# Adapter expert and up projection folded into one matrix per batch, selection on VectorE, softplus on ScalarE, new instruction order

**Profile.** The page is one execution under the profiler, slowest core; times in us unless marked ns, Lnnn a source line. Parts: engine busy times, 40 slices in busy tenths (PEclk is TensorE's granted clock), DMA queues, the critical chain, the costliest instruction groups (busy, mean ns, idle before and its releaser), DMA issues.

```text
span 122.0 us, 3388 instructions; the slowest of 8 cores (121.4 to 122.0 us)
## 1 busy us (share of the span) xinstructions
PE 114.5 (94%) x1224; PEld 103.1 (84%) x1226; DVE 93.8 (77%) x325; ACT 68.3 (56%) x177; POOL 57.8 (47%) x73
## 2 busy tenths in 40 slices
PE   6999999999997999999999999999899999999950
PEld 6898979899996999999998899998588698997720
DVE  0379699979698765479777999989999977582883
ACT  4065164976556167569851666844474577825530
POOL 3024992101000008999999246991785683010131
PEclk9999999999999999999999999999999999999996
DMA  0799799995768991000000000000000000000011
GB/s 0 201 252 241 233 225 326 275 304 213 275 207 271 269 329 51 0 0 0 5 0 3 0 5 0 0 0 8 0 0 5 0 3 5 0 0 5 0 43 43
DMA packets 10160, 11.59 MB, mean 95 GB/s; under 512 B 1360, under 2 KB 6800, under 8 KB 10016
## 3 DMA queue, kind: packets, MB, share of 16 engines
q1 hardware_dynamic: 10000, 11.34, 31.2%
q10 hardware_dynamic: 144, 0.03, 0.1%
HBM read 11.11 MB, written 0.26 MB: 93 GB/s over the span
## 4 chain that ended last, share of the span: by engine, by line
PE 77%; DVE 13%; issue 4%; ACT 2%; POOL 2%; POOLq 0%; DVEq 0%
PE bank L1090 21%; PE bank L958 5%; PE bank L1076 5%; PE bank L1190 5%; PE bank L1078 4%; PE bank L1077 4%; PE bank L1259 3%; PE bank L1204 3%; PE bank L1270 2%; PE bank L1180 2%; PE bank L1138 2%; PE bank L942 2%; PE bank L1159 1%; PE bank L1160 1%; PE bank L1296 1%
## 5 line engine op out<-in xcount | busy, mean ns | idle before, releaser
L866 ACT ACTIVATE hid<-bank,cols 128x128 f32<-128x128 f32 (+1 forms) x96 | 30.5, 409 | 23.3 <-PE bank L1078 18.0
L1090 PE MATMUL bank<-w_in,hid 128*128 128x128 f32 x256 | 32.1, 277 | 0.7 <-DVE x L649 0.7
L1090 PEld LDWEIGHTS bank<-w_in,hid 128*128 128x128 f32 x256 | 30.1, 192 | 1.4 <-issue 1.1
L384 POOL TENSOR_TENSOR rstd<-var_eps,minus_half 128x1 f32<-128x1 f32 (+1 forms) x17 | 10.3, 609 | 38.9 <-DVE var_eps L529 27.1
L402 POOL TENSOR_TENSOR bias<-bias,mask_f 128x512 f32<-128x512 f32 x16 | 19.9, 1277 | 0.0
L428 POOL TENSOR_TENSOR w_in<-w_in,mx 128x512 f32<-128x512 f32 x16 | 16.4, 1042 | 4.5 <-DVE mx L741 4.5
L1076 PE MATMUL bank<-hs_hi,w_parts 128*128 128x128 bf16 (+1 forms) x86 | 18.1, 238 | 0.0
L1078 PE MATMUL bank<-hs_lo,w_parts 128*128 128x128 bf16 (+1 forms) x86 | 18.1, 238 | 0.0
L1077 PE MATMUL bank<-hs_hi,w_parts 128*128 128x128 bf16 (+1 forms) x86 | 18.1, 238 | 0.0
L888 ACT ACTIVATE pT<-bank 128x512 f32<-128x512 f32 x16 | 9.5, 599 | 6.6 <-PE bank L1190 5.6
L649 DVE SCALAR_TENSOR_TENSOR x<-bank,gate,x 128x128 f32<-128x128 f32 x32 | 10.4, 345 | 2.0 <-PE bank L1090 0.7
(11 more groups left out here) (224 smaller groups left out, 221.6 us busy)
## 6 DMA issues: line engine op xcount, KB each, us to landing
w_in<-in_w SPq DMA_DIRECT2D x7, 512.0 KB, 9.5
mats<-in_later_mats SPq DMA_DIRECT2D x1, 1552.0 KB, 15.4
w_in<-in_w SPq DMA_DIRECT2D x2, 256.0 KB, 5.6
x<-in_x SPq DMA_DIRECT2D x2, 128.0 KB, 6.7
rows<-in_rows SPq DMA_DIRECT2D x1, 256.0 KB, 9.2
out<-w_parts SPq DMA_DIRECT2D x4, 64.0 KB, 1.5
mats<-in_style_mats SPq DMA_DIRECT2D x1, 224.0 KB, 3.9
mats<-in_first_mats SPq DMA_DIRECT2D x1, 164.0 KB, 4.0
```

The source lines that it names most:

```text
L384: pool.tensor_tensor(rstd[k][:, at], var_eps[k][:, at], minus_half[:, at], ALU.pow).then_inc(s[f"rstd{k}"], 1)
L866: last = act.activation(hid[:, m % HID_RING, at], banks[HIDDEN[m % 2]][:, at], ACT.Relu, bias=col("exp_b1", e * FC + PER_BANK[t] * p + c))
L1090: last = pe.matmul(tiles_of(Y, t, e % TOGETHER[t] * N[t])[:, b, :], hid[:, m % HID_RING, c0:c0 + S], w_in[:, 1, e, c * D:(c + 1) * D], sta ...
```

**Starting point.**

- median of 3 runs: 123.89 us (123.81 to 124.83)
- profiled execution: own time, and span of its slowest core: 123.78 us, 122.0 us
- TensorE matmul busy: 114.5 us, 94%
- VectorE busy: 93.8 us, 77%
- ScalarE busy: 68.3 us, 56%
- GpSimd busy: 57.8 us, 47%
- chain that ended last: TensorE 77%, VectorE 13%, issue 4%, ScalarE 2%, GpSimd 2%

**Reference program.**

```python
# layer 0, D = 128, E = 8, FF = 512
se = subj_emb[subject_ids]
hyp = relu(se @ hyp_w1 + hyp_b1) @ hyp_w2 + hyp_b2
sty = relu(hyp @ sty_w1 + sty_b1) @ sty_w2 + sty_b2
gamma, beta = split(sty, 2, axis=-1)
gamma = softplus(gamma) + 1e-08
h = h_norm * gamma[:, None, :] + beta[:, None, :]
...
hid = relu(einsum('nd,edf->nef', h_flat, exp_w1) + exp_b1)
eout = einsum('nef,efd->ned', hid, exp_w2) + exp_b2
y = einsum('ned,ne->nd', eout, combine)        # top 2 of 8, combined
# layer 3, A = 32, 16 adapters
hidden = gelu(einsum('bsd,ad->bsa', hidden_states, down_W) + down_b)
valid = (domain_id >= 0) & (domain_id < 16)
expert_out = einsum('bsa,boa->bso', hidden, expert_W[idx]) + expert_b[idx]
hidden = where(valid, expert_out, hidden) + domain_emb[idx]
x = einsum('bsa,da->bsd', hidden, up_W) + up_b + residual
return layernorm(x) * ln_gamma + ln_beta
```

**Change tried.**

- The adapter's weights are chosen on VectorE: for each batch a product with a mask over the 16 adapters and a sum over them (adapter), and the same for the biases (adapter_bias). The matmuls that did this are gone. The choice itself needs a layout of the weights that the host prepares, and their load stands later in the queue.
- fold multiplies the chosen expert matrix, with its bias as one more column, by the up projection on TensorE, once for each batch; ScalarE copies the result. up then uses it directly, and the expert matmul and its bias stage on ScalarE are gone.
- The exponential of softplus moves from GpSimd (a power) to ScalarE, for all four batches at once.
- Five additions into PSUM that began with a matmul by the identity (xb for four batches, x4 for one) begin with a transposition.
- All four lists have a new order, and ScalarE loads its tables at other places.

```diff
-        adapter.2 adapter.3 first.0.0.0 warm.15 first.0.0.1 logits.0 first.0.1.0 second.0.0 norm0.1 first.0.1.1 first.0.2.0 norm0.2 gateT.0
...
-        down.0 down.1 ffn1.3 expert.0 expert.1 x2T.3 x3T.2 up.0 up.1 ffn2.3 down.2 down.3 expert.2 expert.3 up.2 x4.3 up.3""",
...
+        first.0.0.0 first.0.0.1 logits.0 first.0.1.0 first.0.1.1 second.0.0 norm0.1 first.0.2.0 first.0.2.1 norm0.2 gateT.0 second.0.1 bias2.0
...
+        values.11 probsT.12 fold ctx.2 probsT.13 xb.2 xb.1 x2.1 cxT.2 probsT.14 probsT.15 x2.2 values.12 values.13 values.14 values.15 ffb.3 norm3.0
+        xb.3 norm3.1 ctx.3 ffn1.0 cxT.3 norm3.2 ffn1.1 x2.3 ffn1.2 ffn2.0 ffn2.1 norm3.3 ffn2.2 x3T.0 x3T.1 ffn1.3 down.0 down.1 x3T.2 up.0 up.1
+        x2T.3 ffn2.3 down.2 down.3 up.2 x4.3 up.3""",
...
-        embed tables.0 joined split.0 split.1 softplus ln.0 ln.1 first.0.0.0 first.0.0.1 split.2 gates.0 first.0.1.0 first.0.1.1 split.3 split.4
...
+        embed joined split.0 split.1 softplus first.0.0.0 first.0.0.1 split.2 split.3 gates.0 first.0.1.0 first.0.1.1 first.0.2.0 first.0.2.1
...
+        first.0.7.0 first.0.7.1 first.1.0.0 gates.2 tables.0 angles first.1.1.0 first.1.2.0 first.1.3.0 tables.1 first.1.4.0 first.1.5.0 first.1.6.0
...
-        squares ids2.0 ids stats0.0 angles.0 angles.1 hyper1 norm0.0 ids2.1 style1 stats1.0 split.0 split.1 softplus.0 slope.0 style.0 low.0
...
-        weigh.0.1 slope.1 bias2.0 style.1 stats1.2 weigh.0.2 slope.2 low.1 style.2 split.5 weigh.0.3 low.2 split.6 split.7 adapter weigh.0.4 mask
...
+        ids stats0.0 angles.0 ids2.0 squares norm0.0 hyper1 ids2.1 style1 stats1.0 double split.0 softplus slope.0 style.0 low.0 split.1 stats0.1
...
+        angles.2 angles.3 split.5 weigh.0.2 gates1.1 low.1 gates2.1 stats1.2 weigh.0.3 split.6 split.7 slope.2 style.2 gateT.1 weigh.0.4 adapter.0
+        adapter.1 weigh.0.5 mask adapter.2 weigh.0.6 bias2.1 gates1.2 gates2.2 weigh.0.7 gateT.2 products.0 adapter.3 mix.0 weigh.1.0 weigh.1.1
+        low.2 step.0 stats2.0 weigh.1.2 weigh.1.3 norm2.0 selectors ada cond_x.0 ff_split.0 weigh.1.4 weigh.1.5 ff_split.1 bias2.2 low_qk.0.0
+        low_qk.0.1 adapter_bias weigh.1.6 weigh.1.7 sel.0.0 sel.0.1 vee.0 products.1 add.0 add.1 max.0 weigh.2.0 weigh.2.1 mix.1 max.1 add.2 add.3
...
-        pads.1 root0.0 root1.0 softplus.0 softplus.1 constants.0 constants.1 constants.2 adapter pads.0 root0.1 root0.2 root1.1 root1.2 products.0
...
+        pads.1 constants.0 constants.1 root0.0 root1.0 pads.0 root0.1 adapter root0.2 root1.1 root1.2 mask.0 mask.1 products.0 mask.2 mask.3 mask.4
...
-            def softplus(k):
-                at = (group(0), slice(SIZES[0], B))[k]
-                pool.wait_ge(s["gam_abs"], 1)
-                pool.tensor_tensor(sp[:, 2, at], one_e[:, at], sp[:, 1, at], ALU.pow).then_inc(s["gam_exp"], 1)
...
                     dve.wait_ge(s["in_cols"], 16)
-                    dve.tensor_scalar(invalid[:, :], valid[0:A, 0, :], -1.0, 1.0, ALU.mult, ALU.add)
-                    chain(dve.tensor_scalar(onehot[:, 1, :], idf[:, 2, :], col("row"), None, ALU.is_equal))
-                    dve.tensor_tensor(onehot_v[:, :], onehot[0:ED, 1, :], valid[0:ED, 0, :], ALU.mult).then_inc(s["ids2"], 1)
+                    dve.tensor_scalar(invalid[:, :], valid[0:A, 0, :], -1.0, 1.0, ALU.mult, ALU.add).then_inc(s["ids2"], 1)
+                    c0 = COLS["count"][0]
+                    chain(dve.tensor_tensor(picks[:, 1, :, :], cols[0:A, c0:c0 + ED].unsqueeze(1).to_broadcast([A, B, ED]),
+                                            idf[0:A, 2, :].unsqueeze(2).to_broadcast([A, B, ED]), ALU.is_equal))
+                    dve.tensor_tensor(picks[:, 0, :, :], picks[:, 1, :, :], valid[0:A, 0, :].unsqueeze(2).to_broadcast([A, B, ED]), ALU.mult).then_inc(s["picks"], 1)
...
-            def adapter():
-                dve.wait_ge(s["wsel_mm"], 1)
-                dve.tensor_copy(esel[:, :], banks[ADAPT][0:A, ESEL:ESEL + B]).then_inc(s["esel"], 1)
+            def adapter(b):
+                dve.wait_ge(s["picks"], 1)
+                dve.wait_ge(s["in_expert"], 16)
+                dve.wait_ge(s["tail_pad"], 1)
+                if b > 1:
+                    dve.wait_ge(s["chosen_w"], b - 1)
+                chain(dve.tensor_tensor(chosen_w[:, b % 2, :, :], expert_w[:, :, :], picks[:, 0, b, :].unsqueeze(1).to_broadcast([A, A, ED]), ALU.mult))
+                dve.tensor_reduce(wsel[0:A, b, 0:A], chosen_w[:, b % 2, :, :], AX_X, ALU.add).then_inc(s["chosen_w"], 1)
+            def adapter_bias():
+                dve.wait_ge(s["picks"], 1)
+                dve.wait_ge(s["tail_pad"], 1)
+                dve.memset(wsel[A:A + 1, :, A:A + 1], 1.0)
+                dve.wait_ge(s["in_mats"], 16)
+                for k, name in enumerate(("expert_b", "domain_emb")):
+                    last = dve.tensor_tensor(picked[:, k, :, :], picks[:, k, :, :], mat(name, p=A).unsqueeze(1).to_broadcast([A, B, ED]), ALU.mult)
+                chain(last)
+                chain(dve.tensor_tensor(picked[:, 0, :, :], picked[:, 0, :, :], picked[:, 1, :, :], ALU.add))
+                dve.tensor_reduce(wsel[0:A, :, A:A + 1].rearrange("o b i -> o (b i)"), picked[:, 0, :, :], AX_X, ALU.add)
                 dve.wait_ge(s["wtmp"], 1)
-                dve.wait_ge(s["tail_pad"], 1)
-                for r in range(4):
-                    part = banks[ADAPT][A * r:A * (r + 1), 128:128 + A].rearrange("p (i b) -> p b i", b=B)
-                    last = dve.tensor_tensor(wsel[0:A, :, r:A:4], part, wtmp[:, :, r:A:4], ALU.add)
-                last.then_inc(s["wsel"], 1)
+                dve.wait_ge(s["chosen_w"], B)
+                dve.tensor_tensor(wsel[0:A, :, 0:A], wsel[0:A, :, 0:A], wtmp[:, :, :], ALU.add).then_inc(s["wsel"], 1)
             def hyper1():
...
-            def softplus(k):
-                at = (group(0), slice(SIZES[0], B))[k]
-                dve.wait_ge(s["gam_ln"], k + 1)
+            def softplus():
+                dve.wait_ge(s["gam_ln"], 1)
                 dve.wait_ge(s["bet"], 1)
-                dve.scalar_tensor_tensor(gamT[:, at], sp[:, 3, at], 1e-8, sp[:, 0, at], ALU.add, ALU.add).then_inc(s["gam"], 1)
+                dve.scalar_tensor_tensor(gamT[:, :], sp[:, 3, :], 1e-8, sp[:, 0, :], ALU.add, ALU.add).then_inc(s["gam"], 1)
...
-                act.preload_act_table_set(("natural_log_exp_and_others", "gelu_and_others")[k])
+                act.preload_act_table_set(("silu_and_others", "natural_log_exp_and_others", "gelu_and_others")[k])
             def softplus():
                 act.wait_ge(s["sty2"], 1)
                 act.activation(sp[:, 1, :], banks[HYPER][:, 4 * B:5 * B], ACT.Abs, bias=col("gamma_b")).then_inc(s["gam_abs"], 1)
                 act.activation(sp[:, 0, :], banks[HYPER][:, 4 * B:5 * B], ACT.Relu, bias=col("gamma_b"))
+                act.wait_ge(s["gam_abs"], 1)
+                act.activation(sp[:, 2, :], sp[:, 1, :], ACT.Exp, scale=-1.0).then_inc(s["gam_exp"], 1)
                 act.activation(betT[:, :], banks[HYPER][:, 5 * B:6 * B], ACT.Identity, bias=col("beta_b")).then_inc(s["bet"], 1)
-            def logarithm(k):
-                at = (group(0), slice(SIZES[0], B))[k]
-                act.wait_ge(s["gam_exp"], k + 1)
-                act.activation(sp[:, 3, at], sp[:, 2, at], ACT.Ln, bias=1.0).then_inc(s["gam_ln"], 1)
+                act.wait_ge(s["gam_exp"], 1)
...
                 act.activation(hd[0:A, b, :], banks[TAIL[b]][0:A, 0:S], ACT.Gelu, bias=col("down_b")[0:A]).then_inc(s["hd"], 1)
-            def expert(b):
-                act.wait_ge(s["exp_mm"], b + 1)
-                act.wait_ge(s["esel"], 1)
-                act.wait_ge(s["pool_const"], 5)
-                act.activation(h3[0:A, b, :], banks[TAIL[b]][0:A, 0:S], ACT.Identity, bias=esel[:, b:b + 1]).then_inc(s["h3"], 1)
+            def fold():
+                act.wait_ge(s["fold_mm"], 1)
+                act.activation(up_sel[:, :, :].rearrange("p b d -> p (b d)"), banks[FOLD][:, :], ACT.Copy).then_inc(s["up_sel"], 1)
             act.dma_start(cols[:, :], x_in["cols"]).then_inc(s["in_cols"], 16)
-            act.preload_act_table_set("silu_and_others")
...
-            def adapter(i):
-                pe.wait_ge(s["ids2"], 1)
-                pe.wait_ge(s["in_expert"], 16)
-                pe.wait_ge(s["in_mats"], 16)
-                if i == 0:
-                    pe.matmul(banks[ADAPT][0:A, ESEL:ESEL + B], mat("expert_b", p=ED), onehot_v[:, :], start=True, stop=False)
-                    pe.matmul(banks[ADAPT][0:A, ESEL:ESEL + B], mat("domain_emb", p=ED), onehot[0:ED, 1, :], start=False, stop=True)
-                for o in range(A // ADAPT_PARTS * i, A // ADAPT_PARTS * (i + 1), 4):
-                    last = pe.matmul(banks[ADAPT][:, 128 + o:128 + o + B], expert_w[:, o:o + 4, :].rearrange("e o a -> e (o a)"), onehot_v[:, :], start=True, stop=True)
-                if i == ADAPT_PARTS - 1:
-                    last.then_inc(s["wsel_mm"], 1)
...
```

(46 more changed lines are left out.)

113 lines of the change are left out of this document (54 added, 59 removed).

**After the run.** Run time went down by 1.4%.

The changed kernel takes 122.20 us (122.03 to 122.24, 4 runs) against 123.86 us before (123.81 to 124.83): the ratio is 0.9858, 95% interval 0.9822 to 0.9894. The profiled execution took 122.24 us, its slowest core 120.3 us; the medians of the two dies are 119.6 and 119.9 us, against 121.6 and 121.6 before. A run in which one die was clocked lower and took longer than the other, or which lay over 1.5% above the fastest of its kernel, is left out of the ratios.

The account below looks back on a forecast made before the run. TensorE, busy for 94% of the span, was taken as the bound, with serial chains at the start and tail. 123.9 - 1.0 - 0.9 - 0.4 + 0.5 = 122.1 us, with gaps filled 121.9 us; range 120.4 to 123.7.

Parts of the forecast that it names:

- The start, forecast 1.0 us earlier: First layer's style: exponential on ScalarE behind Abs and no adapter matmuls ahead let the experts begin about 1.0 us earlier.
- The other half of the reason: Before the experts: the first expert matmul starts only when twelve last adapter passes (13.67 us, 1.50 us) are done.
- TensorE's work and the tail, forecast 0.9 + 0.4 us: TensorE's matmuls and transpositions: about 0.9 us net saved; ScalarE copies between two matmuls in the tail: 0.4 us more.
- The expert matmuls and their copies: In the tail: four expert matmuls cost 1.4 us; the last batch's uncovered wait for ScalarE copies adds 0.4 us.
- The step that was mis-sized: Fold on TensorE: adds four full-size matmuls, about 1.1 us, earlier than the tail but in a dense stretch.
- The five additions: On TensorE: five additions become transpositions, 0.15 us against 0.27 us each, 0.6 us saved in all.
- VectorE, forecast 0.5 us against: VectorE's added work, spread over several experts, falls mostly beside TensorE's work; 0.5 us put down for it.
- the price of the selections: On VectorE: four multiplications and four reductions of 512 elements a partition, 8 x 0.68 = 5.4 us.
- fill a little of the remaining gaps: New order of the lists may fill some remaining gaps, taking the forecast from 122.1 to 121.9 us.
- The forecast's way to end slower: Experts: VectorE's 5.4 us hold up accumulation; 4 us showing against 2.3 us gains gives 125.6 us; slower by over 1%: 0.09.

**Why the prediction was right, and where it wasn't.**

The forecast was 121.9 us, and 122.2 us were measured. The main cause of the gain is two serial stretches that became shorter, the start by 1.16 us and the tail by 1.4 us in the trace, and each is shown by a run that undoes it. Against them stand 0.5 us that the experts' stretch became longer and 0.4 us at the very end. That the sum came out within 0.3 us is in part luck, as several of its terms were wrong in ways that cancel.

- **The start, forecast 1.0 us earlier: right in size, half wrong in its reason.** The experts' first complete product starts 1.16 us earlier (15.85 to 14.69 us). Before, the power of the softplus stood on GpSimd behind rstd, which ended at 12.03 us, and slope began at 13.21 us; now rstd ends at 12.03 us again and slope begins at 12.06 us. With the exponential as a power on GpSimd again, for all four batches in one instruction, and TensorE kept busy meanwhile, the kernel took 123.56 us, 1.2 to 1.4 us more. The other half of the reason, that the adapter matmuls ahead of the first expert held it up, is wrong: they held its first matmul for about 0.3 us and ended at 15.17 us, and TensorE still waited until 15.85 us for VectorE's hs_lo. The Trainium skill, page "ScalarE: Activation LUTs", section "Table sets: the hidden batching unit", says that exp and ln lie in one table set, so that both take one table load. The trace agrees: with this set loaded first, Exp and Ln stand 0.25 us apart (11.07 and 11.32 us) with no load between them.
- **TensorE's work and the tail, forecast 0.9 + 0.4 us: sizes off, in both directions.** The expert matmuls and their copies were priced at 1.4 + 0.4 = 1.8 us. Without the fold the way from the first ffn1 matmul to the last up is 1.7 or 1.9 us longer, by the place of the last ffn1, so this was about right. The step that was mis-sized is the fold: its four matmuls take 1.1 us of busy time and were counted in full, but the stretch in which they stand is shorter without them by only 0.5 us on the slowest core and 0.2 to 0.3 us on the other seven. On core 0, against the kernel without the fold, TensorE is 0.6 us behind just after it and 0.2 us behind 2 us later; the profile names no wait in which the rest went. With the fold undone and the expert matmuls back in the tail the kernel took 123.90 us, 1.4 to 1.7 us more. The five additions were priced at 0.6 us; begun by matmuls again they cost 0.4 us (122.60 us). At the very end 0.4 us were lost, where three of the four output stores became ready together and were issued one behind the other in 1.29 us; the forecast had no such term. The new order of VectorE's list made them meet.
- **VectorE, forecast 0.5 us against: the net came out so, the price of the selections was nearly double.** Between the first complete expert product and the last accumulation 0.52 us of the early start are lost. The selections cost 6.5 us of VectorE's time in place of the 5.4 us forecast, because the fourth product took 1.79 us in place of 0.67 while GpSimd added the mask to its biases. The Trainium skill, page "SBUF — State Buffer", section "Who interferes with whom", says that a VectorE instruction with two SBUF inputs contends with a GpSimd instruction that reads SBUF, and that one of the two blocks. The trace agrees, with those 1.79 us. Both runs with the selection back on TensorE (123.15 and 124.96 us) lost the clock at the start. In their traces, at full clock, the first and the last accumulation lie 59.75 us apart, against 60.66 us in the changed kernel and 60.27 us in the kernel before. So the selections cost 0.9 us there, and about 0.5 us of that the new order gives back.
- **The order was taken for a small help, and it is a condition.** The forecast let it "fill a little of the remaining gaps". The same operations in the old order took 127.51 us, 5.3 us more. In the trace 3.2 us of that lie between the first and the last accumulation, because VectorE's list held up the accumulations: TensorE was busy for 6.51 us between 32 and 40 us, against 8.00 us in the new order. Another 2 us lie behind them, in attention and the tail, and with the fold but the old order the tail is only 0.3 us shorter than in the kernel before. The forecast's way to end slower, 125.6 us with 4 us of the selections showing, is what happens without the new order: that stretch is then 3.6 us longer than in the kernel before. What the new order brings on the old operations no run shows.
- **The parts don't add up singly.** Undoing the softplus costs 1.2 to 1.4 us, undoing the fold 1.4 to 1.7 us and undoing the additions 0.4 us, together 3.0 to 3.5 us against a gain of 1.7 us. Known on the other side are the selections (0.9 us), the stores (0.4 us), and 0.3 us because the power for all four batches ends that much later than the first of the two powers before. The order has a share in several of these, and no run divides it.

**What to carry to other kernels.**

Look for the serial stretches at the two ends: there a hand-over between engines was paid nearly in full here, while matmuls added to the stretch in the middle showed only in part (0.2 to 0.5 us of 1.1). When work moves to another engine, its list has to be ordered anew with it: the same instructions in the old order were 5.3 us slower. Look at the last instructions of a new order too: a store that becomes ready together with others waits for them. When a wait ahead of TensorE gets longer or its filling narrower, look at the granted clock of each core before reading the time.

**What was not expected of the hardware.**

- **The clock and a short wait.** After 2.2 us without a matmul ahead of the first expert, and 0.4 us more behind its first part, one core was granted 0.61 of the clock from 16 to 24 us and another 1.00, in the same execution and behind the same two waits; their spans were 123.6 and 120.9 us. The clock fell on six of the eight cores. Filled with 34 short matmuls, the same wait left the clock at 1.00 on all eight and the kernel 2.0 us faster.
- **The clock and narrow matmuls.** With 20 passes of four columns directly ahead of the first expert, and 36 short matmuls of 128 columns fewer, the clock fell on all eight cores. With the same passes in four parts and 15 of the wide short ones between and behind them it fell on all eight again: on the slowest it was granted at 0.62 from 9 to 16 us and 0.69 from 16 to 24 us, at 7.00 and 8.00 us of recorded busy time. The kernel before had the same passes, eight of them, then 30 wide short ones, then twelve, and kept 1.00 on all cores. That the narrow passes are the cause isn't shown: on two cores of the second run the clock fell within 0.2 us of the first of them.
- **Casts beside GpSimd.** Eight casts of 128x128 from f32 to bf16 took 215 ns each alone and 756 ns each beside GpSimd's additions of 128x512. The same section of the Trainium skill, "Who interferes with whom" on the page "SBUF — State Buffer", counts casts among the instructions that can take the ports that GpSimd uses; the 756 ns agree.
- **Powers on GpSimd.** A power of 128x2 took 0.67 us and one of 128x4 took 1.00 us.
